# Row broadcasts of a graph-attention kernel on GpSimd's queue, a copy in an earlier phase, and paired result rows

## What was changed

Three things move. The broadcast of the destination numbers goes from SyncE's queue to GpSimd's own, in program order ahead of the gathers of every even step, and each one brings two steps (4 KB to each partition, two buffers of two steps). The copy of x into the padded buffer is issued by ScalarE in the first phase, in five pieces after one for the padding, and the edge layer's end waits for it. The clearing of the slots takes two steps in one DMA. The two results of a node get adjacent rows in `back`, so that the last phase loads a tile's results with one DMA of 2 KB rows where it used two of 1 KB rows.

```diff
-                nc.gpsimd.iota(kp.home[:, :], [[P, NT]], base=SLOT_TILES * P, channel_multiplier=1,
+                nc.gpsimd.iota(kp.home[:, :], [[2 * P, NT]], base=SLOT_TILES * P, channel_multiplier=2,
...
# first phase, ScalarE; COPY_AT = [20, 24, 28, 32, 36]
+                act.dma_start(kp.x_padded[N:NT * P, :], xt[LAST:P, XSETS, :]).then_inc(eb.x_copied, 16)
...
+                    if t in COPY_AT:
+                        few = N // len(COPY_AT)
+                        at = COPY_AT.index(t) * few
+                        if at == 0:
+                            act.wait_ge(eb.x_copied, 16)
+                        act.dma_start(kp.x_padded[at:at + few, :], x[at:at + few, :]).then_inc(eb.x_copied, 16)
...
# edge layers
-        loc = b.sb(f"loc_{layer}", [P, 2, ST * P], BF16)
+        loc = b.sb(f"loc_{layer}", [P, 2, 2, ST * P], BF16)
...
-                def load(s, way, turn):
-                    if not early(s):
-                        sp.wait_ge(gap_ready, s - 1)
-                    step_rows = kp.loc_row[bass.ds(s * ST, ST), :]
-                    sp.dma_start(loc[:, way, :], step_rows.rearrange("i w -> (i w)").unsqueeze(0).to_broadcast(
-                        [P, ST * P])).then_inc(loc_in[way], 16)
-                    if clear is not None:
-                        sp.dma_start(clear[bass.ds(s * CLEAR, CLEAR), :], zeros[0:CLEAR, :]).then_inc(sent_zeroed, 16)
+                def clear_rows(s):
+                    sp.dma_start(clear[bass.ds(s * CLEAR, 2 * CLEAR), :].rearrange("(a p) f -> p a f", a=2),
+                                 zeros[0:CLEAR, :].unsqueeze(1).to_broadcast([CLEAR, 2, D + 1])
+                                 ).then_inc(sent_zeroed, 16)
...
                 def step(s, way, turn):
-                    load(s, way % 2, turn * 2 + way // 2)
-                    if first_layer and way == 0 and (not number(turn) or 1 <= turn <= N // PER_TURN):
-                        sp.dma_start(kp.x_padded[bass.ds((turn - 1) * PER_TURN, PER_TURN), :],
-                                     x[bass.ds((turn - 1) * PER_TURN, PER_TURN), :]).then_inc(x_copied, 16)
+                    if clear is not None and way % 2 == 0:
+                        if not number(s) or s >= SETS:
+                            sp.wait_ge(gap_ready, s - 2)
+                        clear_rows(s)
...
             @block.gpsimd
             def _(pool):
...
+                def load_loc(s, way):
+                    if not number(s) or s >= SETS:
+                        pool.wait_ge(gap_ready, s - 2)
+                    two_steps = kp.loc_row[bass.ds(s * ST, 2 * ST), :]
+                    pool.dma_start(loc[:, way // 2, :, :].rearrange("p a e -> p (a e)"),
+                                    two_steps.rearrange("i w -> (i w)").unsqueeze(0).to_broadcast([P, 2 * ST * P])
+                                  ).then_inc(loc_in[way // 2], 16)
+
                 def gather(s, way, turn):
+                    if way % 2 == 0:
+                        load_loc(s, way)
                     if number(s) and s < AHEAD:
                         return
...
-                def make_hit_t(s, way, pair):
+                def make_hit_t(s, way, turn):
-                    act.wait_ge(loc_in[way % 2], (pair + 1) * 16)
+                    act.wait_ge(loc_in[way // 2], (turn + 1) * 16)
                     if not number(s) or s >= 1:
                         act.wait_ge(hit_t_ready, s)
-                    nc.scalar.activation(gap[:, :], loc[:, way % 2, :], ACT.Abs, bias=kp.minus_node[:, 0:1]
+                    nc.scalar.activation(gap[:, :], loc[:, way // 2, way % 2, :], ACT.Abs, bias=kp.minus_node[:, 0:1]
                                          ).then_inc(gap_ready, 1)
...
# expert phase, the second home of a row
-                    nc.gpsimd.iota(kp.acc[:, t, D:D + 1], [[0, 1]], base=(SLOT_TILES + NT + t) * P, channel_multiplier=1,
+                    nc.gpsimd.iota(kp.acc[:, t, D:D + 1], [[0, 1]], base=(SLOT_TILES + 2 * t) * P + 1, channel_multiplier=2,
...
# last phase
-                    for a in range(2):
-                        sp.dma_start(got[0:few(t), j, a, :], kp.back[bass.ds((t + a * NT + SLOT_TILES) * P, few(t)), :]).then_inc(got_in[j], 16)
+                    sp.dma_start(got[0:few(t), j, :, :],
+                                 kp.back[bass.ds((2 * t + SLOT_TILES) * P, 2 * few(t)), :].rearrange(
+                                     "(p a) d -> p a d", a=2)).then_inc(got_in[j], 16)
...
-                    act.wait_ge(got_in[j], (turn + 1) * 32)
+                    act.wait_ge(got_in[j], (turn + 1) * 16)
```

More of the change, by code:

```diff
@@ L157, in build @@
             eb.seg = eb.sb("seg", [P, NT + 1, HEADS], F32)
+            eb.x_copied = eb.sem("x_copied")
             start_phase(nc, keep, eb, x, src, dst, ((w1, a_src1, a_dst1), (w2, a_src2, a_dst2)))
@@ L217, in start_phase @@
     XSETS = 8
+    COPY_AT = [20, 24, 28, 32, 36]
     with ExitStack() as ctx:
@@ L916, in edge_phase @@
     PEELED = LAG + 1
-    PER_TURN = N // 50
     first_layer = layer == 1
@@ L967, in edge_phase @@
             table_out = b.sem("table2_out")
-            x_copied = b.sem("x_copied")
         else:
@@ L1047, in _ @@
                         sp.dma_start(bias[:, :], b1.rearrange("(c p) -> p c", p=P)).then_inc(small_in, 16)
-                        sp.wait_ge(zeros_ready, 2)
-                        sp.dma_start(kp.x_padded[N:NT * P, :], zeros[0:NT * P - N, 0:D]).then_inc(x_copied, 16)
                     else:
@@ L1057, in _ @@
                     sp.wait_ge(table_out, 16 * NT)
-                    sp.wait_ge(x_copied, 16 * (N // PER_TURN + 1))
+                    sp.wait_ge(eb.x_copied, 16 * 6)
                 else:
@@ L1064, in _ @@
                 if clear is not None:
-                    sp.wait_ge(sent_zeroed, 16 * STEPS)
+                    sp.wait_ge(sent_zeroed, 8 * STEPS)
             @block.gpsimd
@@ L1183, in step @@
                     if not number(s) or s + 2 < STEPS:
-                        make_hit_t(s + 2, (way + 2) % SETS, turn * 2 + (way + 2) // 2)
+                        make_hit_t(s + 2, (way + 2) % SETS, turn + (way + 2) // SETS)
                     if not number(s) or s + 1 < STEPS:
@@ L1958, in add @@
                     m = kp.acc[0:few(t), t, 0:D]
-                    dve.wait_ge(got_in[j], (turn + 1) * 32)
+                    dve.wait_ge(got_in[j], (turn + 1) * 16)
                     nc.vector.scalar_tensor_tensor(m, got[0:few(t), j, 0, :], fb.pick[0:few(t), t, 0:1], m, ALU.mult, ALU.add
```

## The computation

```python
def _gat_layer(x, src, dst, W, a_src, a_dst, b, heads, concat):
    h = (x @ W).reshape(n, heads, -1)
    e = leaky_relu(al_s[src] + al_d[dst], 0.2)
    m = segment_max(e, dst)
    ex = exp(e - m[dst])
    alpha = ex / (segment_sum(ex, dst)[dst] + 1e-16)
    out = segment_sum(h[src] * alpha[:, :, None], dst)
...
x = x + gat2(elu(gat1(layernorm(x))))          # 4 heads of 64, then 1 head of 256
probs = softmax(layernorm(x) @ gate_w + gate_b)
top2_vals, top2_idx = top_k(probs, 2)
x = x + sum over the two of  val * (gelu(xn @ W1[e] + b1[e]) @ W2[e] + b2[e])
```

## The kernel as it stood

| quantity | before |
|---|---|
| time, median of 3 runs | 4917.25 us (4914.32 to 4918.28) |
| the profiled execution's own time | 4919.43 us |
| its span | 4917.7 us |
| PE (TensorE matmul) busy | 3212.6 us (65%) |
| DVE (VectorE) busy | 2845.6 us (58%) |
| ACT (ScalarE) busy | 1673.2 us (34%) |
| POOL (GpSimd) busy | 3438.9 us (70%) |
| moved by DMA | 686.29 MB, mean 140 GB/s |

### Its profile

One profiled execution on the slowest core, in us unless ns is written; L12 is line 12 of the kernel. 1 busy time (PEld: TensorE's weight loads), 2 busy tenths in 40 slices (PEclk: granted clock), 3 DMA queues, 4 the chain that ended last, 5 costly groups with the idle time before them and its releaser, 6 DMA issues. The chain is left out here.

```text
span 4917.7 us, 71899 instructions
## 1 busy us (share of the span) xinstructions
PE 3212.6 (65%) x12879; PEld 2375.9 (48%) x12880; DVE 2845.6 (58%) x7388; ACT 1673.2 (34%) x3669; POOL 3438.9 (70%) x3727
## 2 busy tenths in 40 slices
PE   6566666666666666664666666666666666649993
PEld 5444444444444444443444444444444444427672
DVE  6656556556655655655565665566566556544444
ACT  4333333333333333322333333333333333312222
POOL 5777777777777777766777777777777777737323
PEclk8788887887778778777778777778777787769996
DMA  5555555555555555554555555555555555554225
GB/s 158 140 137 139 140 140 139 140 138 139 139 140 138 138 140 138 139 115 125 141 145 146 144 144 146 145 144 144 146 144 144 146 144 144 138 163 144 87 80 177
DMA packets 327512, 686.29 MB, mean 140 GB/s; under 512 B 78480, under 2 KB 154392, under 8 KB 327165
## 3 DMA queue, kind: packets, MB, share of 16 engines
q0 software_dynamic: 175456, 482.08, 37.5%
q1 hardware_dynamic: 151401, 203.05, 14.8%
q10 hardware_dynamic: 596, 0.53, 0.0%
HBM read 618.23 MB, written 75.11 MB: 141 GB/s over the span
## 5 line engine op out<-in xcount | busy, mean ns | idle before, releaser
L1084 POOL DMA_INDIRECT rows<-table,idx x3296 | 3118.8, 946 | 1015.4 <-issue 969.0
L1233 PE MATMUL bank<-rows,hit 128*128 128x260 f32 (+1 forms) x6656 | 2324.4, 512 | 1459.2 <-DVE acc L1343 1455.7
L1233 PEld LDWEIGHTS bank<-rows,hit 128*128 128x128 f32 x6656 | 1622.8, 256 | 1941.3 <-DVE acc L1343 1448.4
L1330 DVE TENSOR_TENSOR rows<-rows,bank 128x1024 f32<-128x1024 f32 x832 | 974.6, 1212 | 54.2 <-ACT rows L1119 54.2
L1316 DVE TENSOR_TENSOR arg<-rows,bank 128x32 f32<-128x32 f32 (+1 forms) x416 | 73.7, 177 | 1602.1 <-DMA rows<-table,idx 1601.8
L1116 ACT ACTIVATE arg<-arg 128x32 f32<-128x32 f32 (+1 forms) x416 | 91.1, 219 | 2509.4 <-DVE arg L1323 2509.4
L1343 DVE TENSOR_TENSOR acc<-acc,bank 128x260 f32 (+1 forms) x1664 | 697.4, 419 | 29.9 <-PE bank L1233 3.7
L1294 DVE TENSOR_TENSOR hit<-bank,dst_loc 128x256 f32<-128x256 f32 x1664 | 694.4, 418 | 0.0
L1110 ACT ACTIVATE hit_t<-gap,ones 128x1024 bf16<-128x1024 bf16 x416 | 477.6, 1148 | 44.6
L1103 ACT ACTIVATE gap<-loc,minus_node 128x1024 bf16<-128x1024 bf16 x416 | 476.4, 1145 | 12.8 <-DMA loc<-loc_row 12.6
L1220 PE MATMUL bank<-du,hit_t 128*128 x3328 | 311.7, 176 | 69.5 <-ACT hit_t L1110 63.1
(11 more groups left out here) (256 smaller groups left out, 2158.5 us busy)
## 6 DMA issues: line engine op xcount, KB each, us to landing
loc<-loc_row SPq DMA_DIRECT2D x416, 256.0 KB, 3.5
rows<-table,idx POOLq DMA_INDIRECT x3296, 2.8
sent<-zeros SPq DMA_DIRECT2D x208, 66.3 KB
xe<-sent SPq DMA_DIRECT2D x106, 128.5 KB
got<-back SPq DMA_DIRECT2D x96, 128.0 KB, 3.5
fw<-in_L_ffn_W SPq DMA_DIRECT2D x16, 512.0 KB, 8.9
table<-acc POOLq DMA_DIRECT2D x49, 130.0 KB
table<-acc SPq DMA_DIRECT2D x49, 128.5 KB
```

The costliest lines, as they stand in the source:

```text
L1084: pool.indirect_dma_start(rows[:, way, n, 0:R], None, table, bass.IndirectOffsetOnAxis(idx[:, way, n:n + 1], 0)).then_inc(rows_in[way], 16)
L1233: last = nc.tensor.matmul(sum_bank[m][:, 0:R], hit[:, way, n, :], rows[:, way, n, 0:R], start=(n == m * PAIR), stop=(n == (m + 1) * PAIR - 1))
L1330: nc.vector.tensor_tensor(r, r, weight[:, some, :].unsqueeze(3).to_broadcast([P, PIECE, H, D // H]), ALU.mult).then_inc(scaled, 1)
```

## A guess before measuring

GpSimd, issuing a gather every 1.25 us without idle time, was taken to set the pace in both edge layers. 4917 + 145 - 7 + 4 = 5059 us; predicted 5055 us, between 5000 and 5150, with chance 0.88 of slower.

## On the chip

Run time went up by 2.7%.

With the change the kernel takes 5052.46 us (median of 8 runs, 5048.15 to 5056.13) against 4918.37 us before in the same comparison: a ratio of 1.0273, 95% interval 1.0262 to 1.0284. It became 134 us slower.

What follows compares the result with a forecast made beforehand.

Steps and rivals of the forecast that it cites:

- the layers: Both edge layers: 208 broadcast issues added to GpSimd, with address and wait, cost together about 145 us, all on the path.
- The issue's size: Edge layers, GpSimd: each added broadcast issue holds it 0.57 us, as plain 128-row issues did; 208 add 119 us.
- The address and the wait in the loop: Edge layers, GpSimd: another 0.1 to 0.2 us for each added broadcast issue, 20 to 40 us together.
- The late broadcast: Edge layers: ScalarE gets an even step's broadcast later; gathers need sums four steps old, so no new GpSimd stall.
- The copy of x: First phase: the copy adds DMA traffic there, perhaps 4 us.
- The last phase: SyncE's 98 loads take 1.1 us per tile of two; one load per tile saves perhaps 7 us.
- The strongest way to the other side: Edge layers: issue fits into 0.30 us gaps before gathers, only last phase counts; about 4907 us; chance of faster 0.08.

## Looking back

### Why the prediction was right

The forecast was 5055 us, slower, and the kernel takes 5052 us. The mechanism was the one named: issues added to an engine that sets the pace. That the forecast is only 3 us off is in part luck. Its terms add up to 5059 us, and the 4 us between this sum and the forecast are not accounted for; the layers were put at 145 us more and took 124.2 us more between their first and last gathers, the first phase was put at 4 us more and its end moved by 12.5 us, and these two errors go opposite ways.

**The main cause.** In the edge layers GpSimd issued a gather every 1.25 us, 0.95 us of work and a fixed gap of 0.30 us, with no other pause, so it set the pace, and each of the 208 broadcasts moved to its queue held it for 0.593 us, 123.3 us in all. Nothing hid that: the layers took 63.0 and 61.2 us longer between their first and last gather. It was shown from both sides. With only an unused 128-row issue per two steps added to the kernel before, and all broadcasts left on SyncE, the kernel took 5051.44 us against 4924.68 us, a ratio of 1.0259, interval 1.0242 to 1.0276; with only the broadcast put back on SyncE in the changed kernel, the ratio fell from 1.0273 to 1.0015, at 4931.82 us. The Trainium skill, "DMA: Bandwidth & Descriptors", section "Issuing engines are not separate DMA queues", says that DMAs of all issuing engines run on the same 16 DMA engines and that spreading them saves only the time of the issue, "which is usually small relative to the DMA itself". The traces agree with the first part as far as they go: the 4 KB broadcast took 4.5 us to landing from GpSimd and 4.5 us from SyncE. They put a price on the second: an issue's 0.593 us is small beside these 4.5 us, but on a GpSimd without idle time it was paid in full.

**The issue's size** was taken as 0.57 us from the plain issues of the first and last phases; it measured 0.593 us, so 123.3 us over 208 in place of 119. **The address and the wait in the loop** were allowed another 0.1 to 0.2 us per issue, 20 to 40 us, and this was too much. In the trace after the change, 20.64 us passed from the broadcast at 1013.87 us to the next, against 20.0 us for 16 gathers: 0.593 us for the issue, and 0.03 us because the first gather behind it took 0.98 and not 0.95 us. The broadcast began the moment the gather before it ended. Over the whole layers a broadcast cost 0.60 to 0.62 us. So the term measured at most about 6 us.

**The late broadcast**, which leaves only after the gathers of the step before, was expected to cause no stall of GpSimd, and it did not: its idle time before the gathers was 1015.4 us before and 1004.4 us after. It did cause large waits: 1913.5 us of ScalarE for the broadcast and 1741.5 us of TensorE for what is made from it. With the broadcast on SyncE and held back until the rows of the step before had landed, ScalarE waited 1862 us in the same way and the kernel took 4932.9 us, against 4931.8 us with the broadcast sent early. By the program a gather needs sums that are four steps old; it seems that the new waits went into that slack, where ScalarE had waited for its arguments before (2509.4 us, and 745.5 us after the change).

**The copy of x** was put at 4 us, with no working given, and this term was mis-sized: it moved the end of the first phase by 12.5 us, the last table store from 99.6 to 112.1 us. From 60 to 80 us the DMA engines had a share of 0.78 before the change and 0.99 with it, and TensorE did 64 matmuls in place of 97. With the copy put back into layer 1 the last table store came at 100.4 us and the kernel took 5044.0 us, a ratio of 1.0243 in place of 1.0273; layer 1 carried the copy without a cost that shows. ScalarE's own time for the five issues was some 2.7 us, 0.52 us by the median; how much of the 12.5 us is this and how much the full DMA engines was not separated.

**The last phase** was put at 7 us shorter, because SyncE would issue one load per tile of nodes in place of two, and was 8.4 us shorter, 63.1 in place of 71.5 us. The size was right; the reason given was probably not. The whole phase, first before and then after (busy us of the engines with counts, clock, DMA share, GB/s), moved the same bytes faster at the same DMA share:

```profile
4846.20:4917.70 71.50, 0.00 (x0) 0.00 (x0) 43.02 (x98) 24.89 (x49) 26.57 (x49) 0.50 0.81 269
```

```profile
4987.60:5050.70 63.10, 0.00 (x0) 0.00 (x0) 41.41 (x98) 24.83 (x49) 26.55 (x49) 0.50 0.80 305
```

In the middle of the phase, first before and then after, the DMA engines read as full both times, with shares of 1.00 and 1.05:

```profile
4856.00:4896.00 40.00, 0.00 (x0) 0.00 (x0) 29.95 (x69) 17.21 (x35) 18.34 (x34) 0.50 1.00 338
```

```profile
4997.00:5027.00 30.00, 0.00 (x0) 0.00 (x0) 25.53 (x61) 15.59 (x31) 16.27 (x31) 0.50 1.05 408
```

Full engines moved 408 in place of 338 GB/s when the loads had rows of 2 KB in place of 1 KB, and half as many issues of SyncE shortened the time from its first to its last load only from 54.0 to 44.6 us. That speaks for the longer rows and against SyncE's issues as the limit; neither was tried alone, so it is not shown outright.

**The strongest way to the other side**, the broadcast's issue fitting into the 0.30 us gaps before the gathers, did not come about: the gap stands behind the broadcast too, in full. (Its 4907 us also does not follow from the terms given; 4917 us less 7 us is 4910 us.)

### What to carry to other kernels

Find the engine that issues without a pause, here the one with a fixed beat of 1.25 us, and price every instruction moved onto it in full, at the duration that its kind shows elsewhere in the same trace. Its busy share need not be near 100%: GpSimd's was 76% in layer 1 before the change (1497.66 of 1980 us), since the 0.30 us before each gather count as idle although no issue was seen to use them. A wait of hundreds of microseconds on another engine says nothing by itself: look at whether the pacing engine's gaps grew, and move a copy only into a stretch whose DMA share has room for it.

### What the runs showed of the hardware

A plain DMA issue of 128 rows held GpSimd 593 ns with 4 KB per row and 594 ns with 512 bytes, so its cost on the engine did not follow the bytes.

The mean granted TensorE clock over the two layers, 0.80 and 0.78 of full speed before the change, was 0.75 after it (the last three numbers of a line are the clock, the DMA share and the GB/s):

```profile
150.00:2130.00 1980.00, 1123.82 (x4896) 860.08 (x4896) 1158.88 (x2880) 640.17 (x1468) 1512.21 (x1632) 0.75 0.48 132
2310.00:4290.00 1980.00, 1097.14 (x4842) 851.59 (x4842) 1154.19 (x3082) 717.25 (x1454) 1509.50 (x1629) 0.75 0.51 140
```

TensorE's largest wait was 597 pieces of 2.4 us on average before, and 207 pieces of 8.4 us after. The lower clock goes with the late broadcast and not with the slower pace: over the whole run it was 0.786 with the unused issue added to the kernel before, which took 5051.44 us. With the broadcast on SyncE it was 0.787 when sent early and 0.768 when sent late, and the two kernels took the same time, so the lower clock cost nothing that shows while GpSimd set the pace.
